# Cross-attention in split fp32: adapters sent once and expanded on chip, all steps behind the weights' loop in one order, staging tiles inside the probabilities' memory

### Which function is being tuned?

```python
def _lora_linear(x, W, A, B):              # rank 16, SCALING = 2.0
    return x @ W + SCALING * (x @ A @ B)
# x (16, 112, 1024), ctx (16, 375, 1024); NH = 32 heads, NKV = 8, HD = 32
q = heads(_lora_linear(x, Wq, Aq, Bq))
k = repeat(heads(_lora_linear(ctx, Wk, Ak, Bk)), 4)     # Wk, Wv: 1024 x 256
v = repeat(heads(_lora_linear(ctx, Wv, Av, Bv)), 4)
attn = softmax(q @ k.T / sqrt(HD)) @ v
out = x + _lora_linear(attn, Wo, Ao, Bo)
```

### Which lines change?

The three or six copies of each adapter that the host laid side by side are no longer sent: `bkv` becomes 64 KB, `akv_t` 128, `aq` and `ao` 192, `bq` and `bo` 128. ACT writes the copies instead (two instructions where one was, for B and for `akv`). The transfers of `bkv` and `akv` go behind piece 11, those of `aq` and `bq` behind piece 15, which is the last; `wkv` and the first half of the context alternate. `x_a` leaves the loop, six of the eight folds too, and everything behind the loop, on all engines and in SP's queue, goes into `ORDER`, whose places are new throughout. The key staging tiles move to the end of the probabilities' memory (slots 2 and 3), so that the exponentials of the first two slots no longer wait for the second batch row's keys. PSUM banks of `x_a`, folds and the first values change. ACT issues the two halves of the first Wq piece. The diff, cut:

```diff
-XA_BANK = 7
-FOLD_BANKS = (4, 5, 6, 4, 5, 6, 4, 5)
-V_BANKS = (6, 4, 5)
+XA_BANK = 4
+FOLD_BANKS = (5, 7, 5, 7, 5, 7, 5, 7)
+V_BANKS = (3, 4, 5)
 NAT_BANKS = ((0, 1), (2, 3))
 M_BANK = NAT_BANKS[1][0]
 S_BANKS = (7, 6)
-KVAB_AFTER = 9
-QAB_AFTER = 11
-FOLD_AFTER = (11, 12, 13, 14, 14, 15, 15, 15)
-XA_AFTER = 14
+ACT_LOADS = 2
+KVAB_AFTER = 11
+QAB_AFTER = 15
+FOLD_AFTER = (14, 15)
...
+    "xa": [(-10.41, 9.63)],
+    "q_st": [(-19.35, 24.18)],
+    "k_st": [(0.51, 26.24), (34.59, 41.83)],
+    "v": [(11.49, 17.33), (25.90, 45.49), (21.28, 52.12)],
+    "nat": [(21.66, 30.66), (32.02, 43.51), (38.21, 53.15), (57.69, 72.17)],
...
+    def runs(kind, counts):
+        sequence([[(kind, u, i) for i in range(n)] for u, n in enumerate(counts)], WINDOWS[kind])
+
+    for kind, counts in (("xa", (1,)), ("xa_hi", (1,)), ("xa_lo", (1,)), ("xab", (1,)), ("q_hi", (2 * HALVES,)),
+                         ("q_lo", (2 * HALVES,)), ("c_hi", (KC,) * NB), ("c_lo", (KC,) * NB), ("kv_add", (KC,)),
+                         ("kv_hi", (KC,)), ("kv_lo", (KC,)), ("k", (KC,) * NB), ("k_out", (1,) * NB),
+                         ("q_st", (JH,)), ("k_st", (JH,) * NB), ("v", (2 * KC,) * VP), ("v_out", (1,) * VP),
+                         ("nat", (PAIRS,) * NU), ("score", (NS,) * NU), ("pv", (TC,) * NU), ("den", (1,) * NU),
+                         ("inv", (RH,) * NU), ("norm", (1,) * NU), ("at_hi", (1,) * NU), ("at_lo", (1,) * NU)):
+        runs(kind, counts)
+    sequence([[("fold", 0, k) for k in range(len(FOLD_AFTER), KC)]], WINDOWS["fold"])
...
-    akv_t = dram_in("akv_t", [STK, H])
-    bkv = dram_in("bkv", [STK, 2 * KVW])
+    akv_t = dram_in("akv_t", [HD, H])
+    bkv = dram_in("bkv", [HD, 2 * KVW])
...
-    aq = dram_in("aq", [P, KC, LST])
-    bq = dram_in("bq", [LST, H])
+    aq = dram_in("aq", [P, KC, 3 * R])
+    bq = dram_in("bq", [HD, H])
...
+        probs, at = place("probs", [TR, SLOTS, JH, QH], F32, r_p)
+        qs_lo, a2 = place("q_stage_lo", [P, HALVES, RH, ROWS], F32R, r_p)
+        r_ks = at - 2 * ((4 * HALVES * TOK + 31) // 32 * 32)
+        assert a2 <= r_ks and r_ks >= r_p + 2 * 4 * JH * QH
+        ks_hi, a2 = place("k_stage_hi", [P, HALVES, TOK], F32R, r_ks)
         ks_lo, a2 = place("k_stage_lo", [P, HALVES, TOK], F32R, a2)
-        qs_lo, a2 = place("q_stage_lo", [P, HALVES, RH, ROWS], F32R, a2)
-        probs, at = place("probs", [TR, SLOTS, JH, QH], F32, r_p)
...
-                sp.dma_start(wq_raw[n][:, c0:c1], wq[h, k, :, c0:c1]).then_inc(wq_in[i], 16)
+                if i >= ACT_LOADS:
+                    sp.dma_start(wq_raw[n][:, c0:c1], wq[h, k, :, c0:c1]).then_inc(wq_in[i], 16)
                 if n == KVAB_AFTER:
                     sp.dma_start(bkv_raw[:, :], bkv).then_inc(kvab_in, 16)
                     sp.dma_start(akv_raw[:, :], akv_t).then_inc(kvab_in, 16)
                 if n == QAB_AFTER:
                     sp.dma_start(a_raw[:, :, :], aq).then_inc(qab_in, 16)
                     sp.dma_start(b_raw[:, :], bq).then_inc(qab_in, 16)
-            for k in range(KC):
-                sp.dma_start(wkv_raw[:, :, k, :], wkv[k]).then_inc(wkv_in[k], 16)
             for b, (c0, c1) in enumerate(K_COLS):
                 for k in range(KC):
+                    if b == 0:
+                        sp.dma_start(wkv_raw[:, :, k, :], wkv[k]).then_inc(wkv_in[k], 16)
                     sp.dma_start(ct_raw[:, k, c0:c1], ctx_t[k, :, c0:c1]).then_inc(ctx_in[b][k], 16)
 
...
-            for j in range(Q_FIRST):
-                stack_queries(j)
-            sp.wait_ge(folded, KC)
-            stack_keys(0, 0)
-            for j in range(Q_FIRST, JH):
-                stack_queries(j)
-            for j in range(1, JH):
-                stack_keys(0, j)
             for kind, u, i in ORDER:
                 if kind == "max":
                     h, b = UNITS[u]
...
                     else:
                         sp.wait_ge(v_done, VP)
                     load_wo(u)
-                elif kind == "k" and i == KC - 1:
+                elif kind == "q_st":
+                    stack_queries(i)
+                elif kind == "k_st":
+                    if u == 0 and i == 0:
+                        sp.wait_ge(folded, KC)
+                    stack_keys(u, i)
+                elif kind == "o_ab_in":
                     for j in range(JH):
-                        stack_keys(u, j)
-                elif kind == "o_ab_in":
+                        sp.wait_ge(q_in[j], STACK_IN)
                     sp.dma_start(a_raw[:, :, :], ao).then_inc(oab_in, 16)
                     sp.dma_start(b_raw[:, :], bo).then_inc(oab_in, 16)
...
+            pool.tensor_tensor(b_st[2 * HD:3 * HD, :], b_raw[:, :], b_st[0:HD, :], ALU.subtract).then_inc(qab_lo, 1)
...
-                if n == XA_AFTER:
-                    x_a()
-            pe.wait_ge(xa_lo, 1)
-            for h in range(HALVES):
-                for r in range(RH):
-                    c0 = (h * RH + r) * P
-                    mm = pe.matmul(q_dst(h, r), b_st[:, c0:c0 + P], tq_st[:, :], start=False, stop=True,
-                                   skip_group_check=True)
-                    if r % 2:
-                        mm.then_inc(q_done, 1)
+
+            def xa_b():
+                pe.wait_ge(xa_lo, 1)
+                for h in range(HALVES):
+                    for r in range(RH):
+                        c0 = (h * RH + r) * P
+                        mm = pe.matmul(q_dst(h, r), b_st[:, c0:c0 + P], tq_st[:, :], start=False, stop=True,
+                                       skip_group_check=True)
+                        if r % 2:
+                            mm.then_inc(q_done, 1)
...
-
-                    pe.wait_ge(wkv_sum, max(f for f in range(KC)
-                                            if FOLD_BANKS[f] in K_BANKS[HALVES * b:HALVES * (b + 1)]) + 1)
+                    pe.wait_ge(xa_lo, 1)
+                    if b:
+                        pe.wait_ge(wkv_sum, KC)
...
+                raw = a_raw[:, :, :].rearrange("p k (s r) -> p (k s) r", r=R)
+                act.activation(a_st[:, :, :].rearrange("p k (s e r) -> p (k s) e r", e=2, r=R),
+                               raw.unsqueeze(2).to_broadcast([P, 3 * KC, 2, R]), ACT.Copy, scale=LORA
+                               ).then_inc(done, 1)
+                act.activation(b_st[0:HD, :], b_raw[:, :], ACT.Copy).then_inc(done, 1)
+                act.activation(b_st[HD:2 * HD, :], b_raw[:, :], ACT.Copy).then_inc(done, 1)
+                act.activation(a_even[:, :, :].rearrange("p k (s e r) -> p (k s) e r", e=2, r=R)[:, :, 0, :], raw,
                                ACT.Copy, scale=LORA).then_inc(done, 1)
...
+            for i, (n, c0, c1) in enumerate(WQ_PIECES[:ACT_LOADS]):
+                act.dma_start(wq_raw[n][:, c0:c1], wq[n % HALVES, n // HALVES, :, c0:c1]).then_inc(wq_in[i], 16)
+            act.wait_ge(tiny_set, 1)
+            act.activation(tiny[:, 4:8], tiny[:, 0:4], ACT.Copy).then_inc(tiny_set, 1)
...
+                    act.activation(bkv_st[0:HD, :], bkv_raw[:, :], ACT.Copy).then_inc(kvab_hi, 1)
+                    act.activation(akv_st[0:HD, :], akv_raw[:, :], ACT.Copy, scale=LORA).then_inc(kvab_hi, 1)
+                    act.activation(bkv_st[HD:2 * HD, :], bkv_raw[:, :], ACT.Copy).then_inc(kvab_hi, 1)
+                    act.activation(akv_st[2 * HD:STK, :], akv_raw[:, :], ACT.Copy, scale=LORA).then_inc(kvab_hi, 1)
+            act.wait_ge(a_zeroed, 1)
+            act.wait_ge(warmed, 1)
+            ab_hi(qab_in, qab_hi)
...
-                    if u == 0 and i < JH:
-                        act.wait_ge(k_in[1][i], STACK_IN)
+                    if u == 0 and i == 2 * JH:
+                        for g in range(JH):
+                            act.wait_ge(k_in[1][g], STACK_IN)
...
-                    a_lo(qab_hi, qab_lo)
-            wkv_add(0)
-            wkv_add(1)
-            kv_lo(0)
-            wkv_add(2)
-            wkv_add(3)
-            kv_lo(1)
-            kv_lo(2)
-            dve.wait_ge(xa_hi, 1)
-            dve.tensor_tensor(tq_st[STACK_LO, :], ps[STACK_LO, XA_BANK, 0:ROWS], tq_st[STACK_LO, :], ALU.subtract
-                              ).then_inc(xa_lo, 1)
-            for k in range(4, KC):
-                wkv_add(k)
-            kv_lo(3)
-            for i in range(2 * HALVES):
-                q_lo(i)
-            for k in range(4, KC):
-                kv_lo(k)
-            keys_lo(0)
-
+            a_lo(qab_hi, qab_lo)
             for kind, u, i in ORDER:
...
```

More of the change, by code:

```diff
@@ L101 @@
[L101 to L107, removed]
+    "xa": [(-10.41, 9.63)],
+    "xa_hi": [(7.81, 13.18)],
+    "xa_lo": [(3.99, 11.46)],
+    "xab": [(1.10, 7.25)],
+    "q_hi": [(12.27, 20.43)],
+    "q_lo": [(17.75, 18.65)],
+    "c_hi": [(0.21, 21.08), (21.51, 26.07)],
@@ new lines @@
+    "c_lo": [(-51.36, 3.03), (22.05, 33.86)],
+    "kv_add": [(-6.72, 17.21)],
+    "kv_hi": [(11.02, 19.68)],
+    "kv_lo": [(10.19, 17.98)],
+    "fold": [(-1.35, 6.50)],
```

(181 more changed lines are left out.)

35 lines of the change are left out of this document (3 added, 32 removed).

### What did one profiled run look like?

One profiled execution on the slowest core, in us unless ns is written; L12 is line 12 of the kernel. 1 busy time (PEld: TensorE's weight loads), 2 busy tenths in 40 slices (PEclk: granted clock), 3 DMA queues, 4 the chain that ended last, 5 costly groups with the idle time before them and its releaser, 6 DMA issues.

```text
span 156.8 us, 2957 instructions; the slowest of 8 cores (152.0 to 156.8 us)
## 1 busy us (share of the span) xinstructions
PE 139.2 (89%) x868; PEld 110.3 (70%) x868; DVE 94.3 (60%) x114; ACT 72.3 (46%) x136; POOL 73.3 (47%) x61
## 2 busy tenths in 40 slices
PE   5989995769998998899989999986995999999991
PEld 4879984759896998998879973433663556637870
DVE  0256437697998207687847778855799248357011
ACT  1557375725996202015056652889495445601000
POOL 3023211440889999100004990799999915600000
PEclk9999999995999999999999999999998579999999
DMA  6799999999959987699506006967300000110011
GB/s 99 167 273 338 274 263 353 282 280 296 298 134 203 223 197 185 131 181 263 119 2 201 4 2 215 263 161 257 150 0 0 0 4 0 59 59 4 0 55 62
DMA packets 13742, 23.75 MB, mean 151 GB/s; under 512 B 1792, under 2 KB 8704, under 8 KB 13728
## 3 DMA queue, kind: packets, MB, share of 16 engines
q1 hardware_dynamic: 13728, 23.57, 56.1%
HBM read 17.56 MB, written 0.92 MB: 118 GB/s over the span
## 4 chain that ended last, share of the span: by engine, by line
PE 40%; SPq 26%; DMA 10%; DVE 9%; issue 8%; ACT 2%; POOL 2%; DVEq 0%; ACTq 0%; POOLq 0%
SPq L394 10%; DMA x_raw<-x_t 7%; SPq L385 6%; PE ps L620 6%; PE ps L486 5%; PE ps L488 5%; PE ps L487 5%; SPq L365 5%; PE ps L633 5%; PE ps L582 4%; PE ps L652 3%; DMA q_stack<-neg_max 3%; SPq L364 2%; POOL prob_sum L478 2%; DVE wq_lo L869 2%
## 5 line engine op out<-in xcount | busy, mean ns | idle before, releaser
L925 DVE TENSOR_REDUCE maxima<-ps 112x2 f32<-112x750 f32 x32 | 29.5, 935 | 15.3 <-PE ps L582 14.3
L817 ACT ACTIVATE probs<-ps 125x448 f32<-125x448 f32 x48 | 25.4, 543 | 22.0 <-PE ps L620 21.8
L472 POOL TENSOR_TENSOR prob_sum<-probs 125x448 f32<-125x448 f32 x16 | 20.2, 1293 | 31.3 <-ACT probs L817 31.3
L486 PE MATMUL ps<-x_hi,wq_hi 128*128 128x224 f32 x64 | 18.6, 291 | 3.8 <-DVE wq_lo L869 3.7
L454 POOL TENSOR_TENSOR ctx_lo<-ctx_raw,ctx_hi 128x376 fp32r<-128x376 f32 (+1 forms) x16 | 17.7, 1143 | 7.2 <-ACT ctx_hi L742 7.2
L869 DVE TENSOR_TENSOR wq_lo<-wq_raw,wq_hi 128x512 fp32r<-128x512 f32 (+1 forms) x17 | 13.4, 807 | 11.8 <-ACT wq_hi L732 11.5
L620 PE MATMUL ps<-q_stack,k_stack 97*125 97x448 f32 x48 | 19.0, 407 | 1.1 <-DMA q_stack<-neg_max 0.9
L487 PE MATMUL ps<-x_lo,wq_hi 128*128 128x224 f32 x64 | 17.9, 280 | 0.0
L488 PE MATMUL ps<-x_hi,wq_lo 128*128 128x224 f32 x64 | 17.9, 280 | 0.0
L582 PE MATMUL ps<-k_stack,q_stack 96*112 96x376 f32 x64 | 16.8, 343 | 1.3 <-DMA k_stack<-k_stage_lo 0.8
L932 DVE RECIPROCAL inverse<-ps 128x112 f32<-128x112 f32 x16 | 12.1, 814 | 7.7 <-PE ps L652 7.7
(11 more groups left out here) (82 smaller groups left out, 289.7 us busy)
## 6 DMA issues: line engine op xcount, KB each, us to landing
wo_raw<-wo SPq DMA_DIRECT2D x8, 512.0 KB, 6.5
wq_raw<-wq SPq DMA_DIRECT2D x15, 256.0 KB, 7.5
wkv_raw<-wkv SPq DMA_DIRECT2D x8, 256.0 KB, 10.1
q_stack<-q_stage_hi SPq DMA_DIRECT2D x8, 224.0 KB, 3.9
ctx_raw<-ctx_t SPq DMA_DIRECT2D x8, 188.0 KB, 8.2
ctx_raw<-ctx_t SPq DMA_DIRECT2D x8, 187.0 KB, 7.9
x_raw<-x_t SPq DMA_DIRECT2D x8, 112.0 KB, 7.2
q_stack<-q_stage_lo SPq DMA_DIRECT2D x4, 224.0 KB, 4.5
```

What stands on the lines that cost most here:

```text
L472: pool.tensor_tensor(prob_sum[:, j, :], probs[:, first % SLOTS, j, :], probs[:, (first + 1) % SLOTS, j, :], ALU.add).then_inc(sum_half, 1)
L486: pe.matmul(dst, l_hi, r_hi, start=start, stop=False, skip_group_check=shared)
L817: act.activation(probs[:, n % SLOTS, j, :], ps[0:TR, S_BANKS[(NS * u + i) % 2], 0:QH], ACT.Exp, scale=SM).then_inc(exp_done, 1)
L925: dve.tensor_reduce(maxima[:, u % 2, 2 * i:2 * i + 2], ps[0:NQ, bank:bank + 2, off:off + NT], AX.X, ALU.max).then_inc(max_done, 1)
```

### How fast was the old version?

| | |
|---|---|
| Time of three runs | 157.78, 158.14, 160.53 us (median 158.14) |
| Span of the profiled execution, slowest core (6) | 156.8 us; its own device time is not listed beside it |
| Spans of the 8 cores | 152.0 to 156.8 us, mean granted clock 0.945 to 0.978 |
| Busy | PE 139.2, DVE 94.3, POOL 73.3, ACT 72.3 us |
| DMA in 0 to 20 us | 233 GB/s, engines 89% busy |
| Chain of waits, largest shares | PE 40%, SP's queue 26%, DMA 10%, DVE 9% |
| Longest waits of PE | 3.7 us for `wq_lo`, 1.9 for `a_even`, 1.9 for `attn_lo`, 1.3 for `wkv_raw`, 1.3 for `prob_sum` |
| Adapter transfers | `bkv` 192 KB, `akv_t` 384, `aq` 384, `bq` 384 ahead of the last pieces of x and Wq; `ao` 384 and `bo` 384 later |

### Faster or slower?

Run time went down by 2.8%.

The changed kernel took 152.78 us in the median of four runs (151.86 to 156.78); the kernel before took 157.96 beside it. The ratio is 0.972, with a 95% interval of 0.9656 to 0.9783: faster. A ratio here compares only executions in which no part of the chip ran in its slower state, and a kernel with a single such execution has none. The profiled execution took 151.86 us, its slowest core (3) spans 150.0 us, the eight cores 145.7 to 150.0, at a mean granted clock of 0.962 to 1.000.

What follows compares the result with a forecast made beforehand. Input bounds the kernel ahead of the keys (DMA at 294 GB/s), then PE is mostly busy. The query's product by B ends 5.8 us earlier, not all reaching the end; 158.1 less 6 gives 152.0 us, between 147.5 and 157.0.

Steps and rivals of the forecast that it cites:

- Less input ahead of the last weights, 4.0 us earlier: Ahead of the keys: 1,152 KB of adapter transfers removed or moved behind, about 4.0 us; last weights split at 26.4.
- The adapter's chain behind the loop, product by B ending near 36.1 us: Behind the weights' loop: splits, POOL's remainder, products by A and B end near 36.1 instead of 41.93, 5.8 us earlier.
- PE is busy most of the time, so time won ahead of the keys should reach the end: Behind the input-bound front: PE mostly busy, so time won should reach the end unless the new order loses it.
- From 158.1 take 6: Whole kernel: 6 us off 158.1 gives about 152, though the end does not get all of the gain.
- Earlier first maxima and exponentials, worth nothing of their own: In the units: freed stack transfers let these start earlier, but PE has other work there, so no gain was counted.
- Last units, a microsecond or two either way: Last units: their wholly new order could cost or bring a microsecond or two.
- The strongest way to the other side: Units behind the keys: new order idles PE, lower clock after each pause, eating the gain and more: 162 us; slower 0.08.

### Why the prediction came out right, and which of its steps did not hold

The main cause of the gain is two parts that work together. Sending the adapters once brings the query about 5 us earlier, and the new order of the steps lets that reach the end and fills pauses of PE in the units. With the new order and the copies in full the query splits started 4.6 to 4.9 us later than in the change; and between 100 and 120 us PE was busy 19.86 us, 16.21 before. The time is that of the slowest of eight cores, so the table has the mean span of all cores beside it, over the executions behind each ratio. All rows but the first have the rest of the change as well, such as the product by A behind the loop and the moved staging tiles.

| adapters | order of the steps | ratio of the time | mean span, us |
|---|---|---|---|
| in full | of before | 1 | 154.4, 154.5 (on two chips) |
| once | of before | 0.998 | 152.8 |
| in full, old places and new | of the change | 0.990, 0.990 | 152.1, 152.4 |
| once | of the change | 0.972 | 147.8 |

In the new order, sending the copies once is worth 1.8 points of the 2.8, or 4.3 to 4.6 us of mean span; in the old order nothing that the time shows, and 1.6 us of mean span. The new order with full copies is worth 1.0 point, or 2.1 to 2.3 us. Each alone gives some; together they give 6.6 us, more than the sum.

- **Less input ahead of the last weights, 4.0 us earlier.** Right in size, and in part by luck. Their split ended at 26.31 us on core 3, forecast 26.4; the median over the cores is 26.2 instead of 30.3. But with the copies sent in full at their old places, and the rest of the change in, it ended at 29.2 already: the bytes make about 3 of the 4 us, and what makes the last one was not tried. Other profiles with the same small adapters show 27.0 to 27.5, so the profiled execution may have been an early one by about 1 us. It is the bytes that count, not their places: with the copies sent in full the ratio was 0.990 at the new places and at the old ones.
- **The adapter's chain behind the loop, product by B ending near 36.1 us.** Nearly right in sum, at 36.63, by errors that offset each other. The product by A was forecast at 30.9 us, behind POOL's remainder of b, and began at 30.87. That remainder ended at 30.51, but PE had the matmuls of the last weights and two folds to do until 30.87, which the forecast did not add up: the two happened to end 0.36 us apart. The matmuls by A took 1.9 us instead of 3.2, since PE ran there at the granted clock of 1.00, where core 6 of the kernel before had 0.64 between 34 and 38.5 us. The split behind them took longer: DVE added two folded weights first, and the remainder ended at 35.21, forecast 35.0.
- **"PE is busy most of the time, so time won ahead of the keys should reach the end."** This step held in full in the new order only. There a query 4.6 us earlier (copies once instead of in full) brought the last sum of the output 4.7 us earlier. In the old order throughout, a query 2.3 us earlier left the time where it was, at 0.998; only the mean span fell, by 1.6 us. And with the new order ahead of the units but the old list in them, a query 5.0 us earlier brought nothing: the last sum came 0.7 us later than before, the ratio was 1.011. There PE waited 2.4 us for the split of the second batch row's context, which the new order ahead of the units makes late and the old list wants early, and on core 4 2.1 us more for the attention remainder and 0.8 us for the probability sums. PE's busy share could not tell this: what counts is whether the next steps of its fixed order are ready.
- **From 158.1 take 6.** This is more than the 5.8 us forecast at the query, although the end was said not to get all of that. The measured medians differ by 5.2 us. So the sum came out because the new order itself pays, 2.1 to 2.3 us of mean span with full copies, a term that the forecast put at a microsecond or two either way.
- **Earlier first maxima and exponentials, worth nothing of their own.** Doubtful, not settled. With the first maxima sent behind the stack transfers and the exponentials waiting for them the ratio was 0.981 (0.9736 to 0.9877), too near to 0.972 to tell. But the maxima then left 2.6 us after they were ready in the median of the cores, PE waited up to 2.8 us for them, and the mean span was 150.2 us instead of 147.8, part of which may be a later front (1.3 us in the profile).
- **Last units, a microsecond or two either way.** They brought that: on the cores profiled PE's waits for the attention remainder and the probability sums, 1.9 and 1.3 us before, are 0 and 0.2 after, and between 100 and 120 us PE was busy 19.86 us instead of 16.21. The strongest way to the other side, PE idle in the units at a lower clock, occurred in small: core 3 had a granted clock of 0.94 between 80 and 100 us and of 0.89 between 100 and 120.

Not settled is which place in the new list carries how much, nor what the new order ahead of the units adds: with the old one there and the new list of units, the only comparable execution took 153.08 us, at a mean span of 149.1. That the first pair of values fills the pause ahead of the second batch row's keys is read from the traces (on core 4 PE was busy all of 40 to 60 us there, and 17.64 us of it with the old list behind the new order); it was not moved by itself.

### What carries over to other kernels?

Time won in an early stage is only worth what the engine that bounds the kernel can do with it: look for the next thing in its fixed order that does not come earlier as well, and put work between. Test the two halves of such a change crosswise, since each alone may show little or nothing (0.990 and 0.998 here, 0.972 together), and read the mean over the cores beside the slowest one. When half of an order is put back, look for waits that neither whole order has: they belong to the mixture, not to the half. When a milestone in the middle stands still, as the last row maximum did, look at what work is left behind it before calling the gain lost.

### What did the runs show of the hardware?

Inside the weights' loop of the kernel before, DVE's remainder of one piece took 2.88 us, from 30.91, where the mean of all is 0.81; POOL's remainder of b ran from 30.64 to 33.24. The chain of waits of the kernel before shows it:
```profile
30.91 2.88 DVE wq_lo L869
```
After, POOL's remainder stands behind the loop, and the last three pieces took 0.79 us each on DVE:
```profile
25.09 2.37 DVE L898 TENSOR_TENSOR wq_lo<-wq_raw,wq_hi 128x512 fp32r<-128x512 f32 x3 [0.47 <-ACT wq_hi L762]
```
The Trainium skill, "SBUF — State Buffer", section "Who interferes with whom", says that a DVE instruction with two SBUF inputs contends with a GpSimd instruction that reads SBUF, that contention for the port pair which they share is an exclusive lock, and that issue order decides who blocks. The trace agrees: DVE's remainder was issued 0.27 us after POOL's and ended 0.55 us after it. The change takes this collision out of the loop. It was not tried by itself, but with the copies sent in full at their old places it is gone too: the last weight remainder ended at 30.1 us there (median of cores 0 to 3; 33.6 before), and the query splits started only 1.1 us earlier than before.

ACT needed the same 1.04 us to copy `b` on 32 partitions as on 96 before, so writing the copies on the chip costs ACT a full instruction each: bkv and akv took four instructions and 3.3 us of the loop (21.03 to 24.33 us), and ACT went on from there without a pause to the last weights. Whether these copies now hold the weights back was not tried.

At the product by A of the kernel before, behind a pause of PE of 1.33 us, some cores had the lower of the two clocks for part of the time. Core 6, 34 to 38.5 us (us, PE, PEclk, DMA share, GB/s):
```profile
34.00:38.50 4.50, 3.84 (x18) 0.64 0.96 265
```
Four of the eight cores show 1.00 there. The slowest core decides the time, so such a difference is part of it: in the profiled execution after, the cores with a mean clock of 1.000 spanned 145.7 and 147.4 us, the one with 0.962 spanned 150.0.
